# Adjacency hops by shared products: tiles and part sums of A shared between products, more places for tiles, additions placed one by one

**Profiler page.** The page is one execution under the profiler, slowest core; times in us unless marked ns, Lnnn a source line. Parts: engine busy times, 40 slices in busy tenths (PEclk is TensorE's granted clock), DMA queues, the critical chain, the costliest instruction groups (busy, mean ns, idle before and its releaser), DMA issues.

```text
span 1077.0 us, 13511 instructions
## 1 busy us (share of the span) xinstructions
PE 991.3 (92%) x4296; PEld 811.3 (75%) x4296; DVE 788.3 (73%) x1300; ACT 629.2 (58%) x1070; POOL 611.5 (57%) x417
## 2 busy tenths in 40 slices
PE   9999776996987888974999999999999999999998
PEld 7888564875875667853888888888888888888887
DVE  6888455674775577844868778787988787887786
ACT  6999534745663656833555555555555555555552
POOL 3344457667685977846243532866678646327450
PEclk9999987997999999986999999999999999999999
DMA  6998766576476656757422224344585332232534
GB/s 183 245 264 225 231 222 234 192 245 243 174 247 247 238 220 243 292 199 282 162 98 98 98 98 147 128 167 147 212 291 170 129 118 97 91 135 95 175 132 157
DMA packets 63063, 198.48 MB, mean 184 GB/s; under 512 B 6544, under 2 KB 6544, under 8 KB 60944
## 3 DMA queue, kind: packets, MB, share of 16 engines
q1 hardware_dynamic: 53776, 172.45, 48.0%
q10 hardware_dynamic: 9216, 25.17, 5.9%
HBM read 155.65 MB, written 41.94 MB: 183 GB/s over the span
## 4 chain that ended last, share of the span: by engine, by line
PE 71%; DMA 12%; POOL 7%; DVE 4%; issue 3%; ACT 2%; POOLq 0%; ACTq 0%; DVEq 0%
PE ps_proj L605 21%; PE ps_proj L606 20%; PE ps_proj L607 20%; DMA a_raw<-panels 12%; POOL a_raw L500 5%; PE ps_proj L578 2%; PE ps_proj L580 2%; PE ps_proj L579 2%; DVE a_raw L768 2%; POOL r_sum L524 2%; PE ps_turn L561 1%; DVE a_lo L774 1%; ACT a_hi L665 1%; PE ps_proj L612 1%; DVE u_blocks L800 1%
## 5 line engine op out<-in xcount | busy, mean ns | idle before, releaser
L605 PE MATMUL ps_proj<-r_ring,a_hi 128*128 128x512 f32 x1248 | 499.7, 400 | 79.9 <-DVE a_lo L774 79.4
L606 PE MATMUL ps_proj<-r_ring,a_hi 128*128 128x512 f32 x1248 | 495.7, 397 | 0.0
L607 PE MATMUL ps_proj<-r_ring,a_lo 128*128 128x512 f32 x1248 | 494.8, 396 | 0.0
L800 DVE TENSOR_TENSOR u_blocks<-u_blocks,ps_proj 128x512 f32<-128x512 f32 x444 | 292.8, 684 | 120.1 <-PE ps_proj L607 119.6
L605 PEld LDWEIGHTS ps_proj<-r_ring,a_hi 128*128 128x128 f32 x1248 | 240.8, 193 | 139.9 <-DVE a_lo L774 87.5
L524 POOL TENSOR_TENSOR r_sum<-u_blocks 128x512 f32<-128x512 f32 x180 | 245.4, 1381 | 130.2 <-ACT r_ring L687 129.8
L665 ACT ACTIVATE a_hi<-a_raw 128x1024 fp32r<-128x1024 f32 x156 | 165.0, 1058 | 263.4 <-PE ps_proj L607 263.3
L607 PEld LDWEIGHTS ps_proj<-r_ring,a_lo 128*128 128x128 f32 x1248 | 240.3, 193 | 51.6
L606 PEld LDWEIGHTS ps_proj<-r_ring,a_hi 128*128 128x128 f32 x1248 | 241.0, 193 | 49.9
L500 POOL TENSOR_TENSOR a_raw<-a_raw 128x1024 f32<-128x1024 f32 x58 | 139.1, 2400 | 118.3 <-DMA a_raw<-panels 117.0
L780 DVE TENSOR_TENSOR r_ring<-ps_turn,r_ring 128x512 fp32r<-128x512 f32 x308 | 197.6, 683 | 6.7 <-ACT r_ring L687 6.7
(11 more groups left out here) (38 smaller groups left out, 523.6 us busy)
## 6 DMA issues: line engine op xcount, KB each, us to landing
a_raw<-panels SPq DMA_DIRECT2D x168, 512.0 KB, 4.1
a_raw<-a_sums SPq DMA_DIRECT2D x64, 512.0 KB, 3.3
y_spill<-a_raw SPq DMA_DIRECT2D x32, 512.0 KB, 4.3
a_sums<-a_raw ACTq DMA_DIRECT2D x32, 512.0 KB, 4.9
u_blocks<-y_spill SPq DMA_DIRECT2D x16, 1024.0 KB, 7.6
a_raw<-x_units SPq DMA_DIRECT2D x32, 256.0 KB, 3.7
out<-u_blocks ACTq DMA_DIRECT2D x32, 256.0 KB, 2.3
r_sum<-x_units SPq DMA_DIRECT2D x24, 256.0 KB, 4.4
```

Of the source, the lines that this page charges most:

```text
L605: nc.tensor.matmul(bank, hi, u_lo, start=j == 0 and not more, stop=False, skip_group_check=more)
L606: nc.tensor.matmul(bank, hi, u_hi, start=False, stop=False, skip_group_check=more)
L607: last = nc.tensor.matmul(bank, lo, u_hi, start=False, stop=j == QB - 1, skip_group_check=more)
L800: last = nc.vector.tensor_tensor(to, to, ps_hop[e % QB], ALU.add if into[b] > 0 else ALU.subtract)
```

**Old kernel.**

| what | before |
|---|---|
| time, median of 3 runs (lowest to highest) | 1072.48 us (1071.55 to 1075.58) |
| the profiled execution's own time | 1078.76 us |
| its span | 1077.0 us |
| mean granted TensorE clock | 0.962 |
| busy: TensorE, VectorE, ScalarE, GpSimd | 991.3, 788.3, 629.2, 611.5 us |
| DMA | 198.48 MB, mean 184 GB/s |
| loads of a panel of A, 512 KB each | 168, median 4.1 us to landing |
| loads of a stored sum, 512 KB each | 64, median 3.3 us |

**Computes.**

```python
h = maximum(layernorm(x), 0)
x1 = adj @ h; x2 = adj @ x1; x3 = adj @ x2            # per batch
# terms: h, x1, x2, x3 from adj, and x1, x2, x3 from adj once more
y = einsum('bnik,iok->bno', [h, x1, x2, x3, x1, x2, x3], weight)
out = x + y
```

**Modification.** The 26 products come in another order. In the first hop a written table, `LEFTS`, names per product the tiles to load, the additions (into, first, second, sign, and the events that each waits for) and the tile that is split; a tile or a part sum that a later product needs is kept and used again, so 88 tiles are loaded instead of 128. `A_SLOT` gives every loaded tile its place: the five raw slots, and the halves of four more blocks. Two of these are blocks of Y (`SPILLED`), which are stored to memory in the projection and loaded again in the first hop (hop 0 in `Y_LOADS`); two are blocks of U (`FREED`), used once they have been read for the last time. `GPSIMD_ADDS` and `VECTOR_ADDS` give each addition its place: before the right sum with that number on GpSimd, and before that position of VectorE's program (five positions to a step).

```diff
+LEFTS = [
+    (((43, (("split", 0), ("added", 1, 0))),), (), ((0, 43), ("landed", 0, 43))),
+    (((34, (("split", 1),)),),
+     (((1, 34), (0, 43), (1, 34), -1, (("landed", 0, 43), ("landed", 1, 34))),),
+     ((1, 34), ("added", 1, 0))),
...
+]
+GPSIMD_ADDS = {
+    8: [(2, 0), (3, 0)], 9: [(4, 0)], 12: [(5, 0)], 16: [(10, 0), (10, 1)], 18: [(10, 2)], 20: [(11, 0)],
+    22: [(11, 1)], 28: [(11, 2), (12, 0), (12, 1), (12, 2), (13, 0), (13, 1), (13, 2)], 29: [(14, 0), (14, 1)],
...
+    60: [(28, 0), (28, 1), (28, 2), (29, 0), (29, 1), (29, 2), (30, 0), (30, 1)], 64: [(31, 0), (31, 1)],
...
+}
+VECTOR_ADDS = {
+    64: [(14, 2)], 71: [(15, 2)], 111: [(24, 3)], 121: [(25, 3)], 170: [(36, 2)], 180: [(37, 2)], 241: [(50, 2)],
+    251: [(51, 2)],
+}
+SPILLED = (11, 22)
+FREED = (42, 32)
+Y_LOADS = {21: (0, 22), 37: (0, 11), 44: (1, 31), 49: (1, 42), 51: (1, 32), 52: (1, 41), 53: (1, 12), 54: (1, 21), 56: (1, 22), 58: (1, 11)}
+FIRST_LOADS = {16: 0, 27: 1, 29: 2, 30: 3, 31: 4}
...
+        extra = [len(BLOCKS) + BLOCKS.index(b) for b in SPILLED] + [BLOCKS.index(b) for b in FREED]
...
+        def a_tile(k):
+            slot = A_SLOTS[k]
+            if slot < RAW:
+                return a_raw[:, slot, :]
+            i, half = divmod(slot - RAW, 2)
+            return u_blocks[:, extra[i], 2 * half:2 * half + 2, :].rearrange("p r w -> p (r w)")
...
+                if q in SPILLED and row == QB - 1:
+                    sp.dma_start(y_first[SPILLED.index(q), :, :],
+                                 u_blocks[:, len(BLOCKS) + BLOCKS.index(q), :, :].rearrange("p r w -> p (r w)")
+                                 ).then_inc(y_first_stored[q], 16)
...
-            for t in range(STEPS):
-                if t + 4 < STEPS:
-                    load_a(t + 4)
-                if t in Y_PLAN:
-                    load_y(*Y_PLAN[t])
+            for t in range(len(FIRST_LOADS), STEPS):
+                if t - 5 in Y_PLAN:
+                    load_y(HOPS - 1, Y_PLAN[t - 5])
...
+                if t in Y_LOADS:
+                    load_y(*Y_LOADS[t])
+                load_a(t)
...
-            def add_left(t):
-                into = a_raw[:, raw_slot(t, 0), :]
-                for i in range(1, early_adds(t) + 1):
-                    if i == 1:
-                        wait_raw(pool, t, 0)
-                    else:
-                        pool.wait_ge(a_added, early_before(t) + i - 1)
-                    wait_raw(pool, t, i)
-                    nc.gpsimd.tensor_tensor(into, into, a_raw[:, raw_slot(t, i), :],
-                                            ALU.add if lefts(t)[i] > 0 else ALU.subtract).then_inc(a_added, 1)
+            def add_left(t, i):
+                (into, one, two), op, events = left_parts(t, i)
+                for event, h in events:
+                    wait_left(pool, event, h)
+                nc.gpsimd.tensor_tensor(into, one, two, op).then_inc(a_added, 1)
...
             for t in range(STEPS):
                 if t + 1 < STEPS:
                     for k in prepared_at(t + 1):
+                        for add in GPSIMD_ADDS.get(k, []):
+                            add_left(*add)
                         add_right(k)
-                if t + 3 < STEPS:
-                    add_left(t + 3)
...
             for t in range(STEPS):
+                other_part(5 * t)
                 if t:
                     gather(2 * t - 1)
+                other_part(5 * t + 1)
                 if t + 1 < STEPS:
                     left_lo(t + 1)
+                other_part(5 * t + 2)
                 gather(2 * t)
-                for k in prepared_at(t):
+                for i, k in enumerate(prepared_at(t)):
+                    other_part(5 * t + 3 + i)
                     right_lo(k)
-                if t + 2 < STEPS:
-                    add_left_late(t + 2)
```

More of the change, by code:

```diff
@@ L37 @@
     ((22, 42, -12, -23), (21,), (21,)),
[L38 to L50, removed]
 ]
@@ L56 @@
 BLOCKS = [31, 41, 42, 32, 21, 22, 12, 11]
+LEFTS = [
+    (((43, (("split", 0), ("added", 1, 0))),),
+     (),
+     ((0, 43), ("landed", 0, 43))),
+    (((34, (("split", 1),)),),
+     (((1, 34), (0, 43), (1, 34), -1, (("landed", 0, 43), ("landed", 1, 34))),),
+     ((1, 34), ("added", 1, 0))),
+    (((13, (("split", 2),)), (31, (("added", 2, 0), ("split", 3)))),
+     (((2, 13), (2, 13), (2, 31), 1, (("landed", 2, 13), ("landed", 2, 31))),),
+     ((2, 13), ("added", 2, 0))),
+    ((),
+     (),
+     ((2, 31), ("landed", 2, 31))),
+    (((34, (("split", 4), ("added", 5, 1))),),
+     (),
+     ((4, 34), ("landed", 4, 34))),
+    (((14, (("split", 5),)), (44, (("added", 5, 0),)), (42, (("added", 5, 2),))),
+     (((5, 14), (5, 14), (5, 44), 1, (("landed", 5, 14), ("landed", 5, 44))),
+      ((5, 14), (5, 14), (4, 34), -1, (("added", 5, 0), ("landed", 4, 34))),
+      ((5, 14), (5, 14), (5, 42), -1, (("added", 5, 1), ("landed", 5, 42)))),
+     ((5, 14), ("added", 5, 2))),
+    (((23, (("split", 6),)), (34, (("added", 6, 0),)), (31, (("added", 6, 1),)),
+      (33, (("added", 6, 2), ("added", 7, 2)))),
+     (((6, 23), (6, 23), (6, 34), 1, (("landed", 6, 23), ("landed", 6, 34))),
+      ((6, 23), (6, 23), (6, 31), -1, (("added", 6, 0), ("landed", 6, 31))),
+      ((6, 23), (6, 23), (6, 33), -1, (("added", 6, 1), ("landed", 6, 33)))),
+     ((6, 23), ("added", 6, 2))),
+    (((13, (("split", 7),)), (32, (("added", 7, 0),)), (43, (("added", 7, 1),))),
+     (((7, 13), (7, 13), (7, 32), 1, (("landed", 7, 13), ("landed", 7, 32))),
+      ((7, 13), (7, 13), (7, 43), 1, (("added", 7, 0), ("landed", 7, 43))),
+      ((7, 13), (7, 13), (6, 33), -1, (("added", 7, 1), ("landed", 6, 33)))),
+     ((7, 13), ("added", 7, 2))),
+    (((23, (("split", 8), ("added", 9, 0))),),
+     (),
+     ((8, 23), ("landed", 8, 23))),
+    (((32, (("split", 9),)),),
+     (((9, 32), (9, 32), (8, 23), -1, (("landed", 9, 32), ("landed", 8, 23))),),
+     ((9, 32), ("added", 9, 0))),
+    (((32, (("split", 10),)),),
+     (),
+     ((10, 32), ("landed", 10, 32))),
+    (((14, (("split", 11), ("added", 12, 0))), (41, (("added", 11, 0),))),
+     (((11, 14), (11, 14), (11, 41), -1, (("landed", 11, 14), ("landed", 11, 41))),),
+     ((11, 14), ("added", 11, 0))),
+    (((24, (("split", 15),)), (22, (("split", 12),)), (21, (("added", 12, 1),)), (32, (("added", 12, 2),))),
+     (((12, 24), (11, 14), (12, 24), -1, (("added", 11, 0), ("landed", 12, 24))),
+      ((12, 22), (12, 22), (12, 21), -1, (("landed", 12, 22), ("landed", 12, 21))),
+      ((12, 22), (12, 22), (12, 32), -1, (("added", 12, 1), ("landed", 12, 32))),
+      ((12, 22), (12, 22), (12, 24), 1, (("added", 12, 2), ("added", 12, 0)))),
+     ((12, 22), ("added", 12, 3))),
+    ((),
+     (),
+     ((12, 24), ("added", 12, 0))),
+    (((44, (("split", 14),)), (43, (("added", 14, 0),)), (41, (("added", 14, 2), ("added", 15, 1), ("split", 17)))),
+     (((14, 44), (14, 44), (14, 43), -1, (("landed", 14, 44), ("landed", 14, 43))),
+      ((14, 44), (14, 44), (12, 24), -1, (("added", 14, 0), ("added", 12, 0))),
+      ((14, 44), (14, 44), (14, 41), -1, (("added", 14, 1), ("landed", 14, 41)))),
+     ((14, 44), ("added", 14, 2))),
+    (((42, (("added", 15, 0), ("split", 16))),),
+     (((12, 24), (15, 42), (12, 24), -1, (("landed", 15, 42), ("added", 12, 3), ("split", 13), ("added", 14, 1))),
+      ((12, 24), (12, 24), (14, 41), -1, (("added", 15, 0), ("landed", 14, 41)))),
+     ((12, 24), ("added", 15, 1))),
+    ((),
+     (),
+     ((15, 42), ("landed", 15, 42))),
+    ((),
+     (),
+     ((14, 41), ("landed", 14, 41))),
+    (((11, (("split", 18),)), (41, (("added", 18, 0),)), (12, (("added", 18, 1),)), (31, (("added", 18, 2),))),
+     (((18, 11), (18, 11), (18, 41), 1, (("landed", 18, 11), ("landed", 18, 41))),
+      ((18, 11), (18, 11), (18, 12), -1, (("added", 18, 0), ("landed", 18, 12))),
+      ((18, 11), (18, 11), (18, 31), -1, (("added", 18, 1), ("landed", 18, 31)))),
+     ((18, 11), ("added", 18, 2))),
+    (((13, (("split", 19),)),),
+     (),
+     ((19, 13), ("landed", 19, 13))),
+    (((21, (("split", 22),)), (41, (("added", 20, 0),)), (14, (("split", 20),))),
+     (((20, 21), (20, 21), (20, 41), 1, (("landed", 20, 21), ("landed", 20, 41))),
+      ((20, 14), (20, 21), (20, 14), -1, (("added", 20, 0), ("landed", 20, 14)))),
+     ((20, 14), ("added", 20, 1))),
+    (((11, (("split", 21),)), (13, (("added", 21, 0),))),
+     (((21, 11), (21, 11), (21, 13), 1, (("landed", 21, 11), ("landed", 21, 13))),
+      ((21, 11), (21, 11), (20, 21), -1, (("added", 21, 0), ("added", 20, 0)))),
+     ((21, 11), ("added", 21, 1))),
+    (((12, (("added", 22, 0), ("split", 23))),),
+     (((20, 21), (22, 12), (20, 21), -1, (("landed", 22, 12), ("added", 20, 1), ("added", 21, 1))),),
+     ((20, 21), ("added", 22, 0))),
+    ((),
+     (),
+     ((22, 12), ("landed", 22, 12))),
+    (((14, (("split", 24),)),),
+     (),
+     ((24, 14), ("landed", 24, 14))),
```

(175 more changed lines are left out.)

**Outcome.** Faster: a run takes 8.9% less time than it did.

The kernel takes 977.6 us (median of 4 runs, 975.15 to 981.24) where it took 1073.31 us before (4 runs of the same comparison); the ratio is 0.911, 95% interval 0.9076 to 0.9144. That is 95.7 us less. The profiled execution of 977.5 us has a span of 975.7 us.

The account below looks back on a forecast made before the run. The prediction took TensorE in the first hop to be bound by the tiles of A. From 1072.5 us it took 82 us gained there and added 3 us for Y traffic: about 993 us, range 965 to 1032.

Parts of the forecast that it names:

- That tiles bound the first hop, and the other two not: First hop: TensorE is bound by the tiles of A, some 112 us to win; nothing in the other two hops.
- a floor of 282: First hop: the 1248 matmuls of a hop, at 0.226 us each, take 282 us on TensorE.
- That 40 loads fewer and eight more places do it: First hop: 40 of 128 tile loads go, eight more places let loads issue earlier; 82 us gained.
- 25 to 30 us of gaps on GpSimd and lost clock over the floor: First hop: 25 to 30 us of gaps and a little lost clock allowed, putting the hop near 312 us.
- The 278 us of work that was forecast: First hop: GpSimd's work stays at 139.1 + 90.9 + 32.6 + 15.1 = 278 us, 99% of an ideal 282.
- 3 us for the stores and loads of two Y blocks: Two stores and two loads of 1 MB, partly where DMA engines are nearly full: an estimated 3 us lost.
- The way to the other side, one late tile that holds up every queue: First hop stays at 400 us as late tiles delay GpSimd's and VectorE's queues: about 1080 us; slower given 0.03.

**Why the prediction was right.**

The forecast was 993 us, from 965 to 1032; 977.6 us was measured. The main cause of the gain is when a place for the next tile of A comes free, and so when its load can be issued, not how many tiles are loaded: with the same 128 loads, another choice among the five slots alone was worth 39.6 us and eight more places 40.5 us, together 80 of the 95.7 us. GpSimd's wait for tiles to land fell from 117.0 to 16.8 us, and TensorE's wait for a split tile from 79.4 to 8.3 us.

- **That tiles bound the first hop, and the other two not** (112 us to be won there, from the waits of TensorE, 79.4 us, and the clock): right. The spans differ by 101.3 us, all of it in the first hop, which went from about 398 to 297 us against a floor of 282.
- **That 40 loads fewer and eight more places do it**: the two were named together, and they are not alike. With eight more places, all 128 loads, and the additions left by a rule, the kernel took 994.4 us against 1035.0 us with five slots: 40.5 us, by the ratios 0.961 and 0.9233. Sharing tiles moved 1035.0 us to 1030.2 us with five slots and 994.4 us to 989.8 us with thirteen places, in both cases with intervals that overlap. Putting 40 transfers of 512 KB back on the DMA engines in the kernel after, with nothing waiting for them, left the time where it was (ratio 0.9115 against 0.911). (The 40 loads are 21 MB of 67, not 20; nothing in the sum used it.)
- **A part that the prediction did not see: which of the slots a load gets.** The kernel before, with its own products, additions and five slots, took 1035.9 us with another list of slots alone, 39.6 us less by its ratio of 0.9631. Its old list sent the second and the fourth load to the same slot in 8 of the 14 four-tile steps, the new one in 2; with the same slot, load and addition took turns. With the new order of products as well the kernel took 1035.0 us (0.961), which adds nothing clear.
- **25 to 30 us of gaps on GpSimd and lost clock over the floor**: this term was mis-sized. It is 15 us: 8.3 us of TensorE's waits and some 7 us more of busy time than the floor. That GpSimd would be nearly full was right: it was busy 267 of the hop's 297 us, and 95.6 of 100 us in the middle of the hop. The 278 us of work that was forecast count 102 right sums, where a hop has 96; with 96, at the 391.5 us that 288 of them took in the three hops before, it is 270 us. With the additions placed by the rule of the kernel before, and eight of them on VectorE instead of GpSimd, the kernel took 989.8 us (0.9205), some 10 us more, and GpSimd waited 20.8 us instead of 7.8 to start right sums.
- **3 us for the stores and loads of two Y blocks**: this was an estimate that no row stood behind, and they cost nothing that shows. The projection ends at the same 112 us, with the DMA engines at 0.86 instead of 0.82. The kernel with five slots, new order and these transfers took 1035.0 us, the kernel before with the new list and without them 1035.9 us.
- **The way to the other side, one late tile that holds up every queue**: the tiles were early. GpSimd's wait for tiles fell to 16.8 us, so there was little delay to pass on.

That the sum came near is in part luck. It starts from TensorE's floor and asks only that tiles come early, whatever makes them come; so it fits although some 40 of the 95.7 us have a cause that it doesn't name, and although the cause that it names first, fewer loads, moved the time by 3 to 5 us, which is not clear of noise.

So in this order the 95.7 us are about 40 for the choice of slots, 2 for the order of products, 40 for eight more places, 3 for sharing and 10 for placing and moving additions; the 2 and the 3 are not clear of noise. Another order of the steps would divide them otherwise: the old rule for slots with thirteen places wasn't tried, and the list with five slots that was tried is not part of the change, whose own list comes with its places.

The Trainium skill, "Perfetto Trace Analysis", section "Optimization Strategy", says that a gap that repeats on the engine that should be full can mean that there is no room for the next tile. These runs agree (eight more places, 40.5 us), and add that the same gap can come from a bad choice among the places there are (39.6 us).

**What to carry to other kernels.**

Where loads go through a few slots, look before counting bytes at whether the engines that use the tiles wait for them, and at the chain that ended last: load, addition, load, addition in turns, with DMA engines a third idle, says that slots are the limit here. The load queue's own waits don't say it by themselves: it stood about five sixths of the first hop before the change and after it. Try another choice among the slots, by when each really comes free, before you look for more memory, and only then save loads. In this kernel idle blocks of other stages served as slots for the while, and the stores and loads of 1 MB that this took cost nothing that showed.

**What the runs showed of the hardware.**

An addition of 128 x 1024 floats took 2.40 us on GpSimd in the kernel before and 2.41 us in the kernel after, in the mean, although VectorE's busy share over 212 to 312 us had gone from 66 to 80%. But additions of that shape on the two engines do take longer side by side. In the eight traces 429 of GpSimd's 448 took 2.34 to 2.57 us, and the other 19 took 2.77 to 3.48; each of these 19 ran beside such an addition on VectorE. They came in the five runs with another list of slots or with the additions placed by the rule of the kernel before, none in the kernels before and after (times in ns: least, median, most; shared tiles and thirteen places with additions by that rule, then the kernel after):

```profile
L715 POOL TENSOR_TENSOR a_raw<-a_raw x21: 2383/2412/3480, 128.6 to 402.3; 128x1024 f32<-128x1024 f32 x21
L683 POOL TENSOR_TENSOR a_raw<-a_raw x22: 2392/2412/2457, 130.2 to 392.9; 128x1024 f32<-128x1024 f32 x22
```

VectorE's own took 1.21 to 1.23 us in all 29 cases in which GpSimd ran nothing beside them; of the 91 that ran beside a GpSimd instruction 78 took longer, up to 3.31 us. No run moves one such pair alone, so what decides which of two is slowed stays open.

And 306 GB/s over 300 us of the first hop, with 40 copies of 512 KB added to the kernel after, left the time unchanged where 245 GB/s were moved without them, although loads into idle blocks landed 2.6 us later.
